# The remainder of B kept in its PSUM bank, and the logarithm of the softplus put between z and the products of B and C

**Trace summary.** How to read it: one execution, slowest core, us unless ns; L and a number is a source line. 1 busy time by engine, 2 the same in 40 slices (tenths; PEclk the granted TensorE clock), 3 DMA queues, 4 the chain that set the end, 5 groups by cost and what they waited for, 6 DMA issues and landing times.

```text
span 530.5 us, 7922 instructions
## 1 busy us (share of the span) xinstructions
PE 426.0 (80%) x2465; PEld 331.9 (63%) x2465; DVE 413.1 (78%) x745; ACT 412.7 (78%) x788; POOL 415.4 (78%) x445
## 2 busy tenths in 40 slices
PE   1737473595898889897989799978998998998986
PEld 1423152263667766785668576857797786888875
DVE  2068999999998799879996999899969858855320
ACT  5499775768798869896999699868986978876663
POOL 4255994998699689978997999799989895786243
PEclk9957667868899989999999999999998999999999
DMA  7561275076127320655055504650453063150000
GB/s 219 210 274 46 62 208 209 2 195 221 61 52 189 138 102 4 168 149 180 3 157 161 179 2 99 195 200 7 95 145 101 2 120 117 42 81 2 20 11 10
DMA packets 20409, 58.87 MB, mean 111 GB/s; under 512 B 2032, under 2 KB 13344, under 8 KB 14736
## 3 DMA queue, kind: packets, MB, share of 16 engines
q1 hardware_dynamic: 16240, 41.60, 21.2%
q0 software_dynamic: 4128, 16.78, 15.9%
HBM read 39.24 MB, written 2.36 MB: 78 GB/s over the span
## 4 chain that ended last, share of the span: by engine, by line
POOL 51%; issue 17%; PE 13%; DVE 11%; ACT 6%; SPq 1%; DMA 0%; POOLq 0%; ACTq 0%; DVEq 0%
POOL hC L922 23%; POOL xs L902 10%; POOL rstd L892 5%; PE pO L448 5%; DVE hs L798 3%; PE pG L388 3%; PE pH L438 2%; DVE pBC L695 2%; POOL hC L914 2%; POOL reld L951 1%; POOL delta L955 1%; ACT xn L514 1%; POOL vare L889 1%; POOL xs L938 1%; POOL xs L931 1%
## 5 line engine op out<-in xcount | busy, mean ns | idle before, releaser
L922 POOL TENSOR_TENSOR hC<-hs,hC 128x512 f32<-128x512 f32 (+1 forms) x144 | 178.0, 1274 | 21.2 <-DVE hs L798 21.2
L798 DVE TENSOR_TENSOR_SCAN hs<-dA,pBC 128x512 f32<-128x512 f32 (+1 forms) x128 | 146.1, 1142 | 0.2
L448 PEld LDWEIGHTS pO<-m2w,hm 128*128 128x128 f32 x1024 | 123.3, 193 | 19.4 <-issue 18.1
L448 PE MATMUL pO<-m2w,hm 128*128 128x128 f32 x1024 | 128.5, 278 | 7.7 <-ACT ym L527 7.2
L902 POOL TENSOR_TENSOR xs<-xs,ym 128x512 f32<-128x512 f32 (+1 forms) x72 | 87.6, 1217 | 43.5 <-ACT ym L527 36.3
L438 PE MATMUL pH<-x3T,m1wp 128*128 128x512 f32 (+1 forms) x432 | 112.7, 396 | 8.3 <-ACT hm L542 8.2
L695 DVE TENSOR_TENSOR pBC<-u,pBC 128x512 f32<-128x512 f32 (+1 forms) x144 | 90.1, 626 | 32.0 <-PE pBC L420 31.8
L542 ACT ACTIVATE hm<-pH 128x512 f32<-128x512 f32 (+1 forms) x144 | 72.6, 549 | 28.9 <-PE pH L438 27.6
L438 PEld LDWEIGHTS pH<-x3T,m1wp 128*128 128x128 f32 x432 | 74.1, 191 | 27.9 <-ACT hm L542 10.8
L420 PE MATMUL pBC<-bc,sel 96*128 96x512 bf16 (+1 forms) x144 | 56.5, 395 | 36.4 <-DVE hs L798 36.4
L507 ACT ACTIVATE dA<-delta,negA 128x512 f32<-128x512 f32 (+1 forms) x144 | 84.4, 664 | 0.2
(11 more groups left out here) (104 smaller groups left out, 671.0 us busy)
## 6 DMA issues: line engine op xcount, KB each, us to landing
hC<-crows SPq DMA_DIRECT2D x28, 1024.0 KB, 4.3
hC<-hC POOLq DMA_DIRECT2D x14, 1024.0 KB, 6.9
hC<-crows SPq DMA_DIRECT2D x8, 512.0 KB, 3.5
hC<-hC POOLq DMA_DIRECT2D x4, 512.0 KB, 5.1
out<-xs SPq DMA_DIRECT2D x7, 256.0 KB, 5.3
hid<-in_moe_w SPq DMA_DIRECT2D x1, 1024.0 KB, 6.2
m2w<-in_moe_w SPq DMA_DIRECT2D x1, 1024.0 KB, 8.2
ym<-in_conv_rows SPq DMA_DIRECT2D x1, 512.0 KB
```

What stands on the lines that cost most here:

```text
L448: last = nc.tensor.matmul(tok(pO, j), hm[:, (e % 2) * FE + f, j * P:(j + 1) * P], m2w[:, e, f, :], start=(f == 0), stop=(f == FE - 1))
L798: nc.vector.tensor_tensor_scan(hs[:, n % R_H, 0:length(scan)], dA[:, n, 0:length(scan)], wide(B_bank(scan, n), scan), carry[:, n:n + 1] if ...
L922: nc.gpsimd.tensor_tensor(hC[:, n, 0:length(scan)], hs[:, n % R_H, 0:length(scan)], hC[:, n, 0:length(scan)], ALU.mult).then_inc(hC_done, 1)
```

**Old kernel.**

| | us |
| --- | --- |
| median of 3 runs | 536.32 (532.47 to 536.62) |
| profiled execution | 532.42, its span 530.5 |
| busy in the span: PE / DVE / ACT / POOL | 426.0 / 413.1 / 412.7 / 415.4 |
| idle of DVE before the product with B (L695), ended by PE's broadcast | 31.8 |
| idle of POOL before adding an expert (L902), ended by ACT's weighting | 36.3 |
| mean of the remainder's subtraction from PSUM (L809) | 0.606 |
| mean of the last subtraction of the split (L836) | 1.777 |
| table load / logarithm / copy ahead of the clamp (L625, L628) | 1.283 / 0.548 / 0.568 |
| chain that ended last, by engine | POOL 51%, issue 17%, PE 13%, DVE 11%, ACT 6% |

**Reference program.**

```python
# per batch row, D = 128 channels, 16 states
xz = ln(x) @ in_proj.T ; xin, z = split(xz)
xc = silu(causal_conv8(xin) + conv_b)
dbl = xc @ x_proj.T            # 8 columns dt, 16 columns B, 16 columns C
delta = softplus(dt @ dt_proj.T + dt_b)
h[t] = h[t-1] * exp(delta[t] * A) + delta[t] * B[t] * xc[t]     # 16 states
y = sum_n(h[n] * C[n]) + xc * D_param
x1 = ln(x) + (y * silu(z)) @ out_proj.T
x = x + x1 + relu(ln2(x1) @ w1.T + b1) @ w2.T + b2
out = x + sum_e cw[e] * (silu(ln(x) @ w1e) @ w2e)               # top 2 of 8
```

**Modification.** The remainder of B (B and C less their bfloat16 part) is no longer written to a tile of its own in SBUF but in place, in bank 0, and the two copies on ACT and the last subtraction on DVE read it there. The logarithm with its copy goes from slot 8 to slot 6 on ACT, behind the weighting of expert 0, and is written to bank 0 once z has been read. The clamp on DVE goes from slot 9 to 7, POOL's two preparing operations from 7 to 6, POOL's delta and u from 10 to 9. The products of B and C on PE go from slot 7 to 8 and wait for the clamp; their copies on ACT go from 7 to 8, the remainder on DVE from 8 to 9, its two copies on ACT from 9 to 10 and behind the weighting of expert 2. The next user of bank 0 (the transposes) then waits for the whole split of B. In the round ahead of the first scan the logarithm stays in SBUF, in slot 4.

```diff
--- before.py
+++ after.py
@@ -115,7 +115,6 @@
         shift = [sb(f"shift{k}", [P, 2 if k == 0 else 1, NT]) for k in range(4)]
         xn1 = sb("xn1", [P, T])
         xnT = [sb(f"xnT{k}", [P, KC - 1 + T], FP32R) for k in range(2)]
-        resid = sb("resid", [BCP, T])
         mid32 = sb("mid32", [BCP, T])
         crow = mid32[0:2 * NS, :]
         midp = mid32[:, :].bitcast(BF16)[:, 0:T]
@@ -316,12 +315,15 @@
 
             turns = [("t3", (1,), EXPERT, 1, x3T_done, 1, 1), ("out", (2,), MIDDLE, 1, x1_done, 1, 1),
                      ("delta", (3,), FRONT, 0, delta_read, 1, 1), ("router", (4,), EXPERT, 1, rlog_done, 1, 1),
-                     ("z", (5,), FRONT, 0, zs_done, 1, 1), ("t2", (6,), MIDDLE, 1, x2T_done, 1, 1),
-                     ("bc", (7,), FRONT, 0, glim_done, 1, 1), ("h0", (7,), MIDDLE, 1, hid_done, HF, 1),
+                     ("z", (5,), FRONT, 0, glim_done, 1, 1), ("t2", (6,), MIDDLE, 1, x2T_done, 1, 1),
+                     ("bc", (8,), FRONT, 0, bc_done, 2, 2), ("h0", (7,), MIDDLE, 1, hid_done, HF, 1),
                      ("h1", (8,), MIDDLE, 1, hid_done, HF, 2), ("h2", (9,), MIDDLE, 1, hid_done, HF, 3),
                      ("h3", (10,), MIDDLE, 1, hid_done, HF, 4), ("ffn", FFN_AT, MIDDLE, 1, res_done, 1, 1),
                      ("t1", (12,), NORMS, 0, xnfull_done, 1, 1), ("conv", CONV_AT, NORMS, 0, xc_done, 1, 1)]
             assert [(t[0], t[3]) for t in turns if t[3] != BANK[t[0]]] == []
+
+            def z_read(st):
+                return slot_in(st, glim_done, zs_done)
 
             def bank_of(st, k):
                 return z_bank(st) if turns[k][0] == "z" else turns[k][3]
@@ -336,9 +338,7 @@
                     _, _, stage, _, read, per, nth = turns[j % len(turns)]
                     b = stages(r)[stage]
                     if bank_of(stages(r), j % len(turns)) == bank_of(stages(i), k) and b is not None:
-                        if read is glim_done and stages(r)[SCAN] is None:
-                            read = resid_done
-                        pe.wait_ge(read, b * per + nth)
+                        pe.wait_ge(z_read(stages(r)) if read is glim_done else read, b * per + nth)
                         return
 
             def transposes(b, dst, src, done):
@@ -595,7 +595,7 @@
                         if front >= 2:
                             act.wait_ge(yg_done, front - 1)
                         nc.scalar.activation(of(zs, front), wide(pG[z_bank(st)], front), ACT.Silu).then_inc(zs_done, 1)
-                    if front is not None and n == 7:
+                    if front is not None and n == slot_in(st, 8, 7):
                         act.wait_ge(bc_mm, front + 1)
                         if front >= 1:
                             act.wait_ge(crow_stored, 16 * front)
@@ -618,14 +618,6 @@
                     if front is not None and n == 4:
                         act.wait_ge(delta_read, front + 1)
                         nc.scalar.activation(wide(expd, front), wide(expd, front), ACT.Exp, scale=-1.0).then_inc(expd_done, 1)
-                    if front is not None and n == slot_in(st, 8, 4):
-                        act.wait_ge(expd_done, front + 1)
-                        if st[SCAN] is not None:
-                            act.wait_ge(resid_done, front + 1)
-                        nc.scalar.activation(ln_place(st, front), wide(expd, front), ACT.Ln, bias=1.0).then_inc(lnd_done, 1)
-                        if front >= 2:
-                            act.wait_ge(u_done, front - 1)
-                        nc.scalar.activation(of(delta, front), wide(expd, front), ACT.Copy, bias=1.0).then_inc(onepd_done, 1)
                     if expert is not None and n == 5:
                         act.wait_ge(rlog_done, expert + 1)
                         nc.scalar.activation(rexp[:, 0:blocks(expert), :], rlog[:, 0:blocks(expert), :], ACT.Exp).then_inc(rexp_done, 1)
@@ -638,6 +630,14 @@
                     for b, e in experts_at(WEIGH_AT, n, st):
                         if e in ACT_WEIGHS:
                             weigh(b, e)
+                    if front is not None and n == slot_in(st, 6, 4):
+                        act.wait_ge(expd_done, front + 1)
+                        if st[SCAN] is not None:
+                            act.wait_ge(zs_done, front + 1)
+                        nc.scalar.activation(ln_place(st, front), wide(expd, front), ACT.Ln, bias=1.0).then_inc(lnd_done, 1)
+                        if front >= 2:
+                            act.wait_ge(u_done, front - 1)
+                        nc.scalar.activation(of(delta, front), wide(expd, front), ACT.Copy, bias=1.0).then_inc(onepd_done, 1)
                     if middle is not None and 7 <= n < 7 + HF:
                         k = n - 7
                         act.wait_ge(hid_mm, middle * HF + k + 1)
@@ -645,10 +645,10 @@
                             act.wait_ge(m1w_split, 2)
                         nc.scalar.activation(hid[:, k, 0:length(middle)], wide(pG[BANK[f"h{k}"]], middle), ACT.Relu,
                                              bias=vec[:, V_FB + k:V_FB + k + 1]).then_inc(hid_done, 1)
-                    if front is not None and n == 9:
+                    if front is not None and n == 10:
                         act.wait_ge(resid_done, front + 1)
-                        nc.scalar.activation(wide(midp, front)[64:96, :], wide(resid, front)[64:96, :], ACT.Copy).then_inc(midp_done, 1)
-                        nc.scalar.activation(of(bc, front)[32:64, :], wide(resid, front)[32:64, :], ACT.Copy).then_inc(bc_done, 1)
+                        nc.scalar.activation(wide(midp, front)[64:96, :], pG[BANK["bc"]][64:96, 0:length(front)], ACT.Copy).then_inc(midp_done, 1)
+                        nc.scalar.activation(of(bc, front)[32:64, :], pG[BANK["bc"]][32:64, 0:length(front)], ACT.Copy).then_inc(bc_done, 1)
                     for m in DECAYS_AFTER.get(n, ()):
                         b, m = state_at(st, m)
                         if b is not None:
@@ -803,11 +803,11 @@
                         gather(2, middle)
                     if n == 5 and expert is not None:
                         router_tail(expert)
-                    if n == 8 and front is not None:
+                    if n == 9 and front is not None:
                         dve.wait_ge(crow_done, front + 1)
                         dve.wait_ge(bchi_done, front + 1)
-                        nc.vector.tensor_tensor(wide(resid, front), pG[BANK["bc"]][0:BCP, 0:length(front)], of(bc, front),
-                                                ALU.subtract).then_inc(resid_done, 1)
+                        resid = pG[BANK["bc"]][0:BCP, 0:length(front)]
+                        nc.vector.tensor_tensor(resid, resid, of(bc, front), ALU.subtract).then_inc(resid_done, 1)
                     for b, e in experts_at(WEIGH_AT, n, st):
                         if e not in ACT_WEIGHS:
                             weigh(b, e)
@@ -833,9 +833,9 @@
                             router_head(expert)
                     if n == 11 and front is not None:
                         dve.wait_ge(midp_done, front + 1)
-                        nc.vector.tensor_tensor(of(bc, front)[64:96, :], wide(resid, front)[64:96, :], wide(midp, front)[64:96, :],
+                        nc.vector.tensor_tensor(of(bc, front)[64:96, :], pG[BANK["bc"]][64:96, 0:length(front)], wide(midp, front)[64:96, :],
                                                 ALU.subtract).then_inc(bc_done, 1)
-                    if n == slot_in(st, 9, 5) and front is not None:
+                    if n == slot_in(st, 7, 5) and front is not None:
                         dve.wait_ge(onepd_done, front + 1)
                         dve.wait_ge(lnd_done, front + 1)
                         g = ln_place(st, front)
@@ -945,11 +945,11 @@
                             pool.wait_ge(w_loaded, 16 * FRONT_LOADS)
                             nc.gpsimd.tensor_tensor(convf, inw[:, 0:D].unsqueeze(1).broadcast_to([P, KC, D]),
                                                     convb, ALU.mult).then_inc(convf_done, 1)
-                    if n == slot_in(st, 7, 5) and front is not None:
+                    if n == slot_in(st, 6, 5) and front is not None:
                         pool.wait_ge(expd_done, front + 1)
                         nc.gpsimd.tensor_tensor(of(u, front), wide(expd, front), wide(expd, front), ALU.mult).then_inc(limit_done, 1)
                         nc.gpsimd.tensor_tensor(wide(reld, front), wide(reld, front), wide(expd, front), ALU.add).then_inc(relu_e_done, 1)
-                    if n == slot_in(st, 10, 5) and front is not None:
+                    if n == slot_in(st, 9, 5) and front is not None:
                         pool.wait_ge(glim_done, front + 1)
                         pool.wait_ge(relu_e_done, front + 1)
                         nc.gpsimd.tensor_tensor(of(delta, front), wide(reld, front), wide(lnd, front), ALU.subtract).then_inc(delta_done, 1)
```

**Estimate beforehand.** No engine alone was taken as the limit; handover order sets the 55.8 us round. Gains on DVE and ACT less the new, mostly absorbed waits net 0.4 us a round, times seven 2.8 us: 533.5 us, between 526 and 541.

**Effect.** Slower: a run takes 1.9% more time than it did.

The changed kernel takes 544.94 us, the median of 4 runs (542.96 to 547.15), beside 536.47 us for the kernel before on the same chip: a ratio of 1.0193, 95% interval 1.0167 to 1.022. It is slower by 1.9%, outside the range of the prediction.

The account below looks back on a forecast made before the run.

Parts of the forecast that it names:

- POOL's lag: Full-scan rounds, around slot 7: POOL runs about 2 us behind the scans, so most of the added waiting is absorbed.
- Seven equal rounds: Rounds with a full scan: seven make most of the time, each gaining 0.4 us net, 2.8 us in all.
- DVE's wait for the logarithm: After the scan of slot 7: DVE waits some 1.3 us for ACT's table load, logarithm and copy; mostly absorbed.
- PE held in slot 8: PE's product of B and C waits for logarithm and clamp (1.4 us); most is absorbed by POOL's lag.
- the strongest way to the other side: PE, held in slot 8, issues next broadcasts about 1 us late, passed to POOL: 543 us; slower by over 1%: 0.16.
- the hold on the clamp: Slot 8: PE is held by the product of B and C until DVE's clamp is done; about 1 us late.
- The shorter subtraction: Last subtraction of B's split on DVE: median 1593 ns to about 0.6 us, about 1 us a round, not counted in full.
- The copies behind the weighting: ACT's two remainder copies (0.63 us each) move behind the expert output's weighting, for which PE waited 1.33 us.

**Why the prediction was wrong.**

**The main cause.** The change makes PE stand still for about 2 us in slot 8 of the full rounds: 1.58 us until DVE's clamp is done and 0.42 us until ACT has made room. PE's clock then falls from 2.4 to 1.2 GHz for part of the next 5.5 us (granted 0.81 and 0.59), and eight products that took 2.50 us from the first start to the last end take 4.15. This happens in each of the three full rounds compared, the fourth to the sixth with a scan, and each has a second fall 5 us after its start, which only one of them had before. The three are 7.2 us longer, of the 12.7 us between the two profiled spans, and PE is busy 7.9 us longer in them with the same products. With PE kept busy through the same wait by 1.5 us of repeated products the three rounds were 166.79 us, where they are 173.62 us with the change and 166.42 us before it, and the kernel took 540.17 us, 1.0091 times the kernel before (1.0056 to 1.0125), instead of 544.94 us and 1.0193 times (1.0167 to 1.022). The same extra work in the kernel before cost 1.7 us.

**What bounds the kernel.** The prediction said that no engine is the limit and that the order of the handovers is. That was right, but it then reckoned with POOL's lag alone. POOL did absorb its part: its product of state 8 came 0.6 us later in the round (27.8 instead of 27.2 us after the round's start), though scan 8 came 3.8 us later; its lag behind that scan fell from 4.5 to 1.4 us. The round was 2.3 us longer all the same (58.15 instead of 55.82 us), and in the chain that ended last PE and ACT went from 13 and 6% to 30 and 17%, POOL from 51 to 26%: what does not pass through POOL was not absorbed.

**Seven equal rounds.** The sum took a gain of 0.4 us times seven. Of the seven rounds with a scan of 512 tokens only the third to the fifth last 55.8 to 56.4 us in the kernel before, from one addition of b2 on POOL to the next; the others take 34.7, 49.8, 54.3 and 50.9 us. The change made none of the seven clearly shorter: from the first to the last they are -0.1, 2.0, 1.0, 1.8, 2.3, 3.1 and 0.3 us longer.

**DVE's wait for the logarithm.** The prediction put it at 1.3 us a round; it measured 2.13 us in a full round, 14.1 us in 7 waits. It was 1.31 us in a full round of the run in which PE was kept busy and the clock did not fall. The wait alone is absorbed: there scan 8 is 2.8 us later than before, and scan 12 starts 34.8 us into its round, as before (34.9).

**PE held in slot 8: the failing step.** The sum counted PE's wait in slot 8 as mostly absorbed, which left a net gain of 0.4 us a round, and it had no term for the clock behind such a wait. In its place the three full rounds lost 1.8, 2.3 and 3.1 us. The prediction named the hold as the strongest way to the other side, at "about 1 us late" and 543 us, and judged it the less likely. The sign and the size of the time were those of this rival (544.94), but by a different route, so that the agreement is luck: PE took 4.9 us longer between two broadcasts (7.49 instead of 2.56), of which 2.0 are the two waits, 1.1 the products of B and C that stood a slot earlier before, and about 1.7 the low clock (4.15 less 2.50). Had PE been the about 1 us late that was supposed, and at full clock, little would have come of it: with 1.5 us of extra products in slot 8 of the kernel before, the time rose by 1.7 us in all. The trace of the kernel before already had the clock at 0.94 and 0.97 in two rounds, by falls in their first 10 us alone, and these were only 0.5 us longer (56.35 and 56.32 us for 55.82 at 1.00).

**Which wait holds PE.** The prediction put the hold on the clamp. With the logarithm in SBUF, so that the products of B and C waited only for z, the kernel took 550.28 us, and this showed the clamp to be one of two: the products of B and C start at once, PE stood 2.25 us for ACT instead, and a full round had the same length (58.13 us, for 58.15). The trace puts both down to one thing: ACT spends 1.28 + 0.60 + 0.61 us on table load, logarithm and copy, and 1.28 us on loading the other table again, right ahead of the activations that PE needs next. Before, they also stood in its queue, but one slot later, and PE stood 0.41 us for ACT behind them.

**The shorter subtraction.** Right in size and in effect: for 512 tokens 2054 ns on average became 689 (the prediction had about 600), and DVE then waited for ACT's copy (5.2 us in all) where it used to work. With the remainder back in SBUF and every move kept, the kernel took 546.63 us, not to be told apart from 544.94. With the remainder in the bank and no move it took 540.24 us, but its clamp was slower by 3 us a round with both inputs in SBUF (4.4 instead of 1.4 us), so the gain of the bank alone is not measured.

**The copies behind the weighting.** That PE would wait less for ACT's weighting was right, and nothing came of it: these waits (L448) went from 7.2 to 2.7 us, while POOL's for the same weighting (L902) went from 36.3 to 44.2 us.

**What stays open.** Of the 12.7 us of the spans, 5.5 lie elsewhere: 2.0 in the second round with a scan, in which PE stands 2.7 us in slot 8, 1.0 in the third, then come the three full rounds compared above, 0.3 in the one behind them, 2.0 from there to the end, and 0.2 ahead of it all. In the rounds with halves PE waits 0.64 and 1.38 us at a granted clock of 1.00, so that part is not the clock. None of these came back with PE kept busy, and nothing was run that takes it apart. Open too is why the clock falls 5 us into the full rounds of the changed kernel: the waits ahead of that place are those of the kernel before (1.38 and 1.92 us), yet with PE kept busy in slot 8 two of these three falls were gone.

**What to carry to other kernels.**

A wait of PE has two prices: the wait itself, which other engines' slack may absorb, and the clock behind it, which makes PE's next work longer (here by 1.65 us behind stops of 2.0 us). Where the granted clock in the rows of before is 1.00 and PE is nearly as busy as the others, ask first whether a change makes a stop without any product, as the one of about 2 us here; then look at the clock of the stretches behind it, and compare rounds at the same clock. And an ACT operation that needs another table is to be counted with both loads, at the place where the next engine needs ACT.

**What the runs showed of the hardware that was not expected.**

The clock fell after a short stop of TensorE. In the changed kernel it was 1.00 up to a stop of 1.58 us and a further 0.42 us, and 0.81 and 0.59 behind it. It does not do so every time: in the round before these three the same 1.59 and 0.42 us left it at 1.00 for the next 6 us, and with PE's waits of 1.20 and 0.40 us in one round of the kernel that had the moves alone it stayed at 1.00 too. The Trainium skill, "TensorE: Matmul & The Clock Gate", section "HAM oscillation — how this bites in real kernels", tells of waits that put the clock down again and again in a loop, paid at each turn; the three rounds here, each with its fall in slot 8, agree, though the waits that it tells of are longer (3 to 5 us for a DMA) than the 1.58 and 0.42 us measured here.

An operation of DVE with both tensor inputs in SBUF is much slower beside POOL than the same one with an input in PSUM. The clamp's two operations took 696 and 691 ns with an input in the bank. In the kernel with the remainder in the bank and no move they took 2436 and 1931 ns on average from SBUF, with single ones of the first up to 4911 ns:

```profile
L839 DVE SCALAR_TENSOR_TENSOR lnd<-delta,lnd x9: 532/1336/4911, 27.6 to 429.5; 128x512 f32<-128x512 f32 x7, 128x256 f32<-128x256 f32 x2
```

It is POOL's work at the same time that counts: in the first round of the kernel before both operations read from SBUF too, POOL was idle from 27.8 to 29.4 us, and they took 691 ns each. The last subtraction shows the same in small: 552 to 2799 ns from SBUF before, 422 to 689 ns with one input in the bank. The Trainium skill, "SBUF — State Buffer", section "Who interferes with whom", says that a DVE instruction with two SBUF inputs contends with a GpSimd instruction that reads SBUF, and one with at most one SBUF input does not; the numbers agree.
